# A two-layer kernel: keys' diagonal blocks copied by ScalarE, the triangular inverse on VectorE alone, scatters, loads and batch norm moved

### Which function is being tuned?

```python
# layer 0, delta rule: chunks of C = 32, 4 heads of 32
att = where(tri, 0, -(kb @ k.T))                 # (b, h, n, 32, 32)
for i in range(1, 32):                           # the inverse, row by row
    att[..., i, :i] += einsum('j,jk->k', att[..., i, :], att)[:i]
att += eye
u, w = att @ v, att @ kb
def step(S, (q_i, k_i, u_i, w_i)):               # the scan, 16 steps of a sequence
    local = where(strict, 0, q_i @ k_i.T)
    u_adj = u_i - w_i @ S
    return S + k_i.T @ u_adj, q_i @ S + local @ u_adj
fir_s, fir_l = dwconv(v, 3 taps), dwconv(v, 31 taps)
# layer 0, experts
top_w, top_i = top_k(xn @ gate_w + gate_b, 2)    # of 8
out = sum_e combine[:, e] * (gelu(xn @ w1[e] + b1[e]) @ w2[e] + b2[e]) + shared
# layer 1, product keys
xn = (x - mean) * rsqrt(var + EPS) * gamma + beta     # batch norm over all tokens
sim = keys . (xn @ w_q.T); top 8 of each half, top 8 of the 64 sums, 8 heads
out = sum sigmoid(score) * gelu(x . down[i]) * up[i]
```

### What was edited?

Twelve scatters in place of 24 stand ahead of the first key product, the others follow later products. The queue asks for the first four expert weights ahead of a wait instead of after it, and each sequence's keys are stored ahead of its Gram blocks. All four heads of the inverse are VectorE's. The store of the inverse and the loads for steps 0 and 1 no longer wait for each other. ScalarE copies the four diagonal blocks of a step's keys into buffers that GpSimd has cleared once; GpSimd's spread is gone. TensorE's and ScalarE's last expert tile ahead of the scan comes after the first step's product. ScalarE applies the batch norm.

```diff
-SCAT0 = 24
+SCAT0 = 12
 # ScalarE, layer 1
+            def bn_apply(b, r):
+                act.wait_ge(S("bn_v"), NB + 4)
+                act.activation(xb[:, r, :], xT[:, seq(b)], ACT.Identity, scale=bnc[:, 2:3],
+                               bias=bnc[:, 3:4]).then_inc(S("xb_ready"), 1)
...
+                    if h == 5 and q == 1 and not final(b):
+                        bn_apply(b + 1, 1 - r)
 # VectorE, layer 1
-            def bn_apply(b, r):
-                dve.tensor_scalar(xb[:, r, :], xT[:, seq(b)], bnc[:, 2:3], bnc[:, 3:4], ALU.mult,
-                                  ALU.add).then_inc(S("xb_ready"), 1)
...
-                if q == 1 and not final(b):
-                    bn_apply(b + 1, 1 - r)
 # SyncE's queue
+            def turned_out(b):
+                r = b % 2
+                sp.wait_ge(S("k_turned"), b + 1 + CREDIT)
+                sp.dma_start(klv_d[:, b * NCH:(b + 1) * NCH, 0, :], kt[:, r]).then_inc(S(f"cst_out{r}"), 16)
...
-                sp.wait_ge(S("k_turned"), b + 1 + CREDIT)
-                sp.dma_start(klv_d[:, b * NCH:(b + 1) * NCH, 0, :], kt[:, r]).then_inc(S(f"cst_out{r}"), 16)
             for b in range(NB):
                 if b == NB - 1:
                     sp.wait_ge(S("route"), ROUTED)
                     sp.wait_ge(S("scattered"), 16 * 2 * NT)
+                    for j in range(EWN):
+                        expert_of(j)
+                        weights_in(j)
                     sp.wait_ge(S("ya_mm"), NB + 1)
                     for j in range(EWN):
                         if j >= 2:
                             sp.wait_ge(S(f"ld_xg{j % 2}"), 16)
                         rows_in(j)
-                        expert_of(j)
-                        weights_in(j)
+                turned_out(b)
                 chunk_out(b)
 # GpSimd
+            pool.wait_ge(S("ya_mm"), NB + 1)
+            pool.memset(Kb[:, 0], 0.0).then_inc(S("scan_zero"), 1)
+            pool.memset(Kb[:, 1], 0.0).then_inc(S("scan_zero"), 1)
             pool.memset(Gb[1], 0.0).then_inc(S("scan_zero"), 1)
             pool.wait_ge(S("ld_att"), 16)
-            substitute(pool, slice(0, HP), S("subst"), RP[:, 0:HP * 256], 0)
...
-            def keys_spread(n):
-                pool.wait_ge(S(f"ld_lv{n % 2}"), 16 * (n // 2 + 1))
-                if n >= 2:
-                    pool.wait_ge(S("sc_kv"), n - 1)
-                pool.tensor_tensor(
-                    Kb[:, n % 2].rearrange("p b (h c) -> p b h c", h=H),
-                    kl[:, n % 2, :, 0:C].unsqueeze(2).to_broadcast([P, NB, H, C]),
-                    blocks4.unsqueeze(1).to_broadcast([P, NB, H, C]), ALU.mult).then_inc(S("sc_k"), 1)
...
-            for n in range(NCH):
-                keys_spread(n)
 # TensorE
-                if j > 0:
+                if j > 0 and j < NTB - 1:
                     tile_out(j - 1, pb[4])
-            tile_out(NTB - 1, pb[4])
...
-            pe.wait_ge(S("he_ready"), MB * NTB)
+            tile_out(NTB - 2, pb[4])
             step_m(0, 0)
+            tile_out(NTB - 1, pb[4])
 # ScalarE, scan
+            def keys_spread(n):
+
+                act.wait_ge(S(f"ld_lv{n % 2}"), 16 * (n // 2 + 1))
+                if n >= 2:
+                    act.wait_ge(S("sc_kv"), n - 1)
+                for h in range(H):
+                    at = slice(h * C, (h + 1) * C)
+                    op = act.activation(Kb[at, n % 2, :, at], kl[at, n % 2, :, 0:C], ACT.Copy)
+                op.then_inc(S("sc_k"), 1)
+            act.wait_ge(S("scan_zero"), 6)
+            keys_spread(0)
             m_back(0)
+            tile_back(NTB - 1, pb[4])
+            keys_spread(1)
             m_back(1)
...
                 tile_part(n, 1)
+                if n + 2 < NCH:
+                    keys_spread(n + 2)
                 tile_part(n, 2)
 # VectorE, inverse
-            substitute(dve, slice(HP, H), S("subst_v"), RT[:, 0:(H - HP) * 256], 0)
+            substitute(dve, slice(0, H), S("subst_v"), RP[:, 0:H * 256], 0)
```

More of the change, by code:

```diff
@@ L302, in over_stages @@
             body(NB + 1, 1, False, False, True, False)
-        HP = 2
         diag = RA[:, :].rearrange("p (h x) -> p h x", h=H)[:, :, 0:C * C:C + 1]
@@ L664, in tile @@
                     output(b, q, r)
+            bn_apply(0, 0)
             scores_in(0, 0, 0)
@@ L713, in vector_layer1 @@
             dve.tensor_tensor(bnc[:, 3:4], col("bbeta"), bnc[:, 3:4], ALU.subtract).then_inc(S("bn_v"), 1)
-            dve.wait_ge(S("bn_v"), NB + 4)
             def top(b, q):
@@ L790, in tile @@
                 weigh_hidden(b, q, r)
-            bn_apply(0, 0)
             picks(0, 0)
@@ L901, in _ @@
                 if j == 2:
-                    sp.wait_ge(S("scan_zero"), 3)
+                    sp.wait_ge(S("scan_zero"), 5)
                     values_in(0, 0)
@@ L975, in _ @@
             pool.memset(Vb[:, 1], 0.0).then_inc(S("scan_zero"), 1)
+            pool.wait_ge(S("ya_mm"), NB + 1)
+            pool.memset(Kb[:, 0], 0.0).then_inc(S("scan_zero"), 1)
+            pool.memset(Kb[:, 1], 0.0).then_inc(S("scan_zero"), 1)
             pool.memset(Gb[1], 0.0).then_inc(S("scan_zero"), 1)
             pool.wait_ge(S("ld_att"), 16)
-            pool.wait_ge(S("beta_in"), 16)
-            substitute(pool, slice(0, HP), S("subst"), RP[:, 0:HP * 256], 0)
-            pool.wait_ge(S("inv_ready"), 2)
-            pool.dma_start(inv_d, att[:, :, :, :]).then_inc(S("inv_out"), 16)
             pool.memset(Gb[0], 0.0).then_inc(S("scan_zero"), 1)
[L984 to L991, removed]
-            def keys_spread(n):
-                pool.wait_ge(S(f"ld_lv{n % 2}"), 16 * (n // 2 + 1))
-                if n >= 2:
-                    pool.wait_ge(S("sc_kv"), n - 1)
-                pool.tensor_tensor(
-                    Kb[:, n % 2].rearrange("p b (h c) -> p b h c", h=H),
-                    kl[:, n % 2, :, 0:C].unsqueeze(2).to_broadcast([P, NB, H, C]),
-                    blocks4.unsqueeze(1).to_broadcast([P, NB, H, C]), ALU.mult).then_inc(S("sc_k"), 1)
             def gathers(n):
@@ L1011, in _ @@
             pool.wait_ge(S("ya_mm"), NB + 1)
-            for n in range(NCH):
-                keys_spread(n)
+            pool.wait_ge(S("inv_ready"), 1)
+            pool.dma_start(inv_d, att[:, :, :, :]).then_inc(S("inv_out"), 16)
+            pool.wait_ge(S("scan_zero"), 6)
+            pool.wait_ge(S("inv_out"), 16)
+            inv_n = inv_d.rearrange("(b n) h i j -> n h i b j", b=NB)
+            for h in range(H):
+                pool.dma_start(Gb[0][h * C:(h + 1) * C, :, h * C:(h + 1) * C], inv_n[0, h]).then_inc(S("inv_out"), 16)
+            for h in range(H):
+                pool.dma_start(Gb[1][h * C:(h + 1) * C, :, h * C:(h + 1) * C], inv_n[1, h]).then_inc(S("inv_in1"), 16)
+            pool.wait_ge(S("inv_out"), 80)
+            pool.wait_ge(S("inv_in1"), 64)
             pool.wait_ge(S("ys_out0"), 16 * ((NTL + 1) // 2))
@@ L1190, in _ @@
                 tile_hidden(j, 2 * (j % 2))
-                if j > 0:
+                if j > 0 and j < NTB - 1:
                     tile_out(j - 1, pb[4])
-            tile_out(NTB - 1, pb[4])
             def step_m(n, r):
-                if n < 2:
-                    pe.wait_ge(S("inv_out"), 16 + 64 * (n + 1))
+                if n == 0:
+                    pe.wait_ge(S("inv_out"), 80)
+                elif n == 1:
+                    pe.wait_ge(S("inv_in1"), 64)
                 else:
@@ L1494, in _ @@
                     tile_back(j - 1, pb[4])
-            tile_back(NTB - 1, pb[4])
             def tile_part(n, at):
@@ L1809, in _ @@
             dve.wait_ge(S("beta_in"), 16)
-            substitute(dve, slice(HP, H), S("subst_v"), RT[:, 0:(H - HP) * 256], 0)
+            substitute(dve, slice(0, H), S("subst_v"), RP[:, 0:H * 256], 0)
             for b in range(EARLY, NB):
                 early_taps(b)
-            dve.wait_ge(S("inv_ready"), 2)
+            dve.wait_ge(S("inv_ready"), 1)
             dve.memset(Sb, 0.0).then_inc(S("sc_sb"), 1)
```

### What did one profiled run look like?

One profiled execution on the slowest core, in us unless ns is written; L12 is line 12 of the kernel. 1 busy time (PEld: TensorE's weight loads), 2 busy tenths in 40 slices (PEclk: granted clock), 3 DMA queues, 4 the chain that ended last, 5 costly groups with the idle time before them and its releaser, 6 DMA issues.

```text
span 1471.6 us, 21887 instructions
## 1 busy us (share of the span) xinstructions
PE 1166.6 (79%) x6730; PEld 923.5 (63%) x6730; DVE 1213.0 (82%) x2326; ACT 810.3 (55%) x1164; POOL 838.8 (57%) x549
## 2 busy tenths in 40 slices
PE   3967998678798889988865888778877778778863
PEld 2435666567698888755544565566666667666663
DVE  5395998699699999977765455899999999999995
ACT  2575684234232222355544444787767777777753
POOL 0057562299321111277730002899989999999994
PEclk9987897689689999988867999999989989999986
DMA  7002332746644444111120000000000000000001
GB/s 250 4 33 59 83 79 53 207 118 170 182 107 108 111 112 99 31 40 42 50 93 1 1 0 1 1 1 1 1 1 0 0 1 0 0 0 1 1 1 57
DMA packets 176385, 77.17 MB, mean 52 GB/s; under 512 B 111389, under 2 KB 166566, under 8 KB 175910
## 3 DMA queue, kind: packets, MB, share of 16 engines
q1 hardware_dynamic: 171802, 65.39, 17.5%
q0 software_dynamic: 4496, 10.76, 2.4%
HBM read 49.04 MB, written 27.07 MB: 52 GB/s over the span
## 4 chain that ended last, share of the span: by engine, by line
DVE 34%; PE 31%; issue 11%; POOL 11%; ACT 7%; DMA 2%; SPq 1%; DVEq 1%; ACTq 0%; POOLq 0%
DVE RF L1843 10%; DVE RW L786 7%; PE bank L552 5%; ACT bank L654 4%; POOL xs_d L955 3%; PE bank L539 3%; DVE RP L758 3%; PE bank L1280 3%; DVE RP L755 2%; POOL RA L323 2%; POOL RP L319 2%; PE bank L529 2%; PE bank L482 2%; DVE RP L764 2%; PE bank L1297 1%
## 5 line engine op out<-in xcount | busy, mean ns | idle before, releaser
L440 POOL TENSOR_TENSOR RW<-RW 128x1024 f32<-128x1024 f32 x256 | 495.0, 1970 | 174.8 <-ACT RW L636 142.7
L786 DVE SCALAR_TENSOR_TENSOR RW<-RW,RP,bank 128x1024 f32<-128x1024 f32 x256 | 313.4, 1277 | 25.1 <-ACT bank L654 24.7
L654 ACT ACTIVATE bank<-RW 128x1024 f32<-128x1024 f32 x256 | 260.3, 1026 | 62.9 <-DVE RW L786 50.5
L552 PEld LDWEIGHTS bank<-con,RW 128*128 128x128 f32 x2048 | 243.4, 148 | 69.0 <-issue 36.7
L552 PE MATMUL bank<-con,RW 128*128 128x128 f32 x2048 | 268.4, 285 | 20.2 <-DVE RW L786 16.4
L1843 DVE SCALAR_TENSOR_TENSOR RF<-RV,small,RF 128x512 f32<-128x512 f32 x208 | 182.3, 877 | 6.3
L539 PE MATMUL bank<-RK 128*128 128x128 f32 x512 | 87.7, 341 | 87.8 <-DVE RK L774 87.8
L539 PEld LDWEIGHTS bank<-RK 128*128 128x128 f32 x512 | 80.5, 247 | 111.8 <-issue 84.1
L997 POOL TENSOR_TENSOR RW<-RH,con 128x1024 f32<-128x1024 f32 x16 | 39.3, 2461 | 161.6 <-PE bank L1226 157.6
L1009 POOL DMA_INDIRECT RK<-ys_d,slot x64 | 70.9, 1108 | 53.2 <-DMA ys_d<-RH 29.0
L1173 PE MATMUL bank<-RH,RW 128*128 128x256 f32 x312 | 88.0, 432 | 13.5 <-issue 13.5
(11 more groups left out here) (265 smaller groups left out, 2328.4 us busy)
## 6 DMA issues: line engine op xcount, KB each, us to landing
RW<-in_w SPq DMA_DIRECT2D x78, 256.0 KB, 3.0
xs_d<-RS SPq DMA_DIRECT2D x1, 4992.0 KB, 17.5
RH<-xs_d SPq DMA_DIRECT2D x39, 128.0 KB, 3.0
ys_d<-RH SPq DMA_DIRECT2D x39, 128.0 KB, 2.9
klv_d<-RA SPq DMA_DIRECT2D x8, 512.0 KB, 5.9
RH<-klv_d SPq DMA_DIRECT2D x16, 256.0 KB, 3.5
RA<-in_x SPq DMA_DIRECT2D x4, 512.0 KB, 6.0
gram_d<-RA SPq DMA_DIRECT2D x8, 256.0 KB, 3.5
```

Of the source, the lines that this page charges most:

```text
L440: pool.tensor_tensor(Z[:, h].rearrange("p (i j) -> p i j", i=NK), sim[:, q % 2, h, 0, :].unsqueeze(2).to_broadcast([P, NK, NK]), sim[:, q ...
L552: mm = pe.matmul(pb[2 + e // 4][:, (e % 4) * P:(e % 4 + 1) * P], Z[:, h, e * P:(e + 1) * P], ident, start=(h == 0 and e % 4 == 0), stop=(h ...
L654: act.activation(SG[:, h % RING, :], Z[:, h, :], ACT.Sigmoid).then_inc(S("sg_done"), 1)
L786: dve.scalar_tensor_tensor(Z[:, h, :], Z[:, h, :], t8[:, q % 2, h, 7:8], SG[:, h % RING, :], ALU.is_ge, ALU.mult).then_inc(S("mk_done"), 1)
```

### What were the times without the change?

| what | us |
|---|---|
| median of 3 runs | 1467.53 |
| the profiled execution, its own time | 1473.44 |
| its span | 1471.6 |
| busy: TensorE, VectorE, ScalarE, GpSimd | 1166.6, 1213.0, 810.3, 838.8 |
| first stage, the part after routing | about 85 to 271 |
| Gram blocks back, start and end | 283.1 to 292.3 |
| inverse: VectorE's heads, GpSimd's heads | 292.4 to 363.8, 292.4 to 368.2 |
| VectorE's FIR taps between inverse and scan | 363.7 to 391.3 |
| TensorE's last expert product ahead of the scan starts | 380.4 (2.59 long) |
| scan, distance of two steps (VectorE's state product at 406.94, 421.11, 435.28) | 14.2 |
| ScalarE, one 128x256 gelu of an expert tile | 0.472 |
| GpSimd, one spread of keys (128x1024, 16 of them) | 2.461 |
| layer 1, 1000 to 1200: VectorE, GpSimd, ScalarE busy | 190.5, 185.2, 152.1 |

### Faster or slower?

The kernel now needs 3.6% less time.

| kernel | median, us (runs) | ratio to before, 95% interval |
|---|---|---|
| before | 1467.78 (4 runs, 1465.45 to 1475.61) | |
| after | 1416.77 (4 runs, 1412.30 to 1418.17) | 0.9638 (0.9596 to 0.968) |

The kernel is 51.0 us, 3.6%, faster. The profiled execution of after has a span of 1414.4 us, 57.2 us less than that of before; some 6 us of this come from the profiled run of before, which at 1473.44 us lies 5.7 us above its median.

What follows compares the result with a forecast made beforehand. It took VectorE to set the scan's step, with TensorE becoming the second bound. Its terms, 9 (first stage) + 9 (inverse) + 24 (scan) + 2 (batch norm), summed to 44 us, giving 1423.5 us, range 1404 to 1442 us.

Steps and rivals of the forecast that it cites:

- The main cause, the scan: Scan: with GpSimd's spreads gone, VectorE's step falls from 14.2 to 12.4 us; largest term, counted as 24 us.
- TensorE as the second bound: Scan: TensorE needs nearly 12 us a step, so of up to 30 us only 24 are counted.
- the 2.0 that the prediction had read for the taps: Scan: taps at 0.78 us each alone against 1.00 beside a spread, 2.0 us a step.
- its 12.4: Scan: VectorE's step in us once GpSimd's spreads are gone, in place of 14.2.
- up to 30: Scan: most that 15 steps could gain without GpSimd's spreads, in us; 24 of it counted.
- a sinking one had been feared: Scan, way to slower: ScalarE's copies lengthen each step's chain by 1.6 us, TensorE's clock sinks; 1485 us, slower 0.03.
- ScalarE's four copies: Scan: some 0.4 us each, by 472 ns for 256 columns; they fit into ScalarE's idle time.
- The first stage: Start: 12 of 24 scatters moved behind later products; first key product up to 15 us earlier, counted as 9 us.
- The stretch between stage and scan: Inverse and earlier keys' copy: TensorE is at expert tiles until 383 us, so only 9 us counted.
- The inverse's price: Inverse, all four heads on VectorE alone: about 60 us instead of 76, at 1.12 ns an element.
- only the wait up to GpSimd's spread and a little of the loading falls away: Ahead of the scan: with expert tiles until 383 us, the wait to 389.97 us and some loading go, 9 us.
- The batch norm: Batch norm: its eight applications leave a VectorE that is 95% busy, counted as 2 us.

### Why was the prediction right, and which stretch it mis-sized?

It had said 1423.5 us, 44 us faster, in a range of 1404 to 1442; measured were 1416.77 us, 51 us faster.

"First state" and "last state" are the first and the last transposition of the scan's state on VectorE, 14 steps apart.

**The main cause, the scan, was right: GpSimd's product holds up VectorE's taps.** It was counted as 24 us; from the first to the last state the scan went from 197.1 to 171.2 us, 25.9 us, and the 208 FIR taps from 182.3 to 156.1 us, 26.2 us. With the spreads alone back on GpSimd the kernel took 1438.5 us and the scan 199.2 us. With ScalarE's copies kept and a product on GpSimd that nobody reads, it took 1444.5 us, 27.7 us more than after. One tap in a step then took 2.7 us in place of 0.76, the one that came while GpSimd's product ran; in one such step that product took 2.36 us and the tap ended 0.55 us after it. So it isn't the keys' path but the product itself. The Trainium skill, "SBUF — State Buffer", section "Who interferes with whom", says that a VectorE instruction with two SBUF inputs contends with a GpSimd instruction that reads SBUF; its section "Summary: rules for kernel authors" says that the one of the two that is issued second is fully blocked until the other finishes. The trace agrees: the taps in the scan read both inputs from SBUF, 751 ns each alone and 877 on average beside the spreads. The taps behind the inverse, whose second input is PSUM, took 0.73 us in the kernel before while a 6.3 us product of GpSimd (from 361.95 us) ran:

```profile
366.37 0.73 DVE L1803 SCALAR_TENSOR_TENSOR RF<-RV,small,bank 128x512 f32<-128x512 f32 x1
```

**TensorE as the second bound: not seen to cost anything.** The prediction took 6 of its 30 us off for it. In after TensorE is busy for 169.6 of the 171.2 us from first to last state, so it has no room, but VectorE doesn't wait for it once in them: the step became 12.2 us, which is 14.2 less the 2.0 that the prediction had read for the taps (its 12.4 is 0.2 more than its own terms give). That 24 came so near to 25.9 is in part luck: the hold-up was 1.85 us a step in the mean of 14 steps, where "up to 30" had 2.0 in 15. TensorE's granted clock in the scan, 0.88 to 0.97 before, rose to 1.00 (400 to 550 us in both), where a sinking one had been feared. ScalarE's four copies, 0.41 us each, fitted, as was forecast: they add 26.2 us of busy time, and ScalarE still waited 30.7 us for the state's transposition (57.2 before).

**The first stage, right.** Counted as 9 us, it ended 9.7 us sooner; with the 24 scatters put back alone it ended 9.3 us later and the kernel took 1425.0 us, 8.2 us more. VectorE was busy for 49.9 of the 50 us from 100 us on, against 33.2 before.

**The stretch between stage and scan was mis-sized: counted as 9 us, it gave 13.9.** The inverse's price was right: 60 us were forecast for VectorE alone, 62.3 measured, with the first scaling at 1.08 ns an element (4.42 us for 4,096). What failed was the step "only the wait up to GpSimd's spread and a little of the loading falls away". Of the 13.9 us, 11.2 lie between TensorE's first product of the scan and the first state (383.49 to 406.46 us before, 371.16 to 382.92 after). The wait for the spread was 5.3 us of them. The larger part, left out of the sum, is TensorE's clock: before, the four products ahead of the first state started 3.4 us apart, in after 1.8 us apart, which is 4 x 1.6 = 6.5 us. The remainder partly cancels: the first product itself is 1.8 us shorter, and the last tile, moved behind it, takes some 2 us. In the timeline of TensorE in the kernel before:

```profile
383.49 3.65 PE L1206 MATMUL bank<-RH,RT 128*128 128x64 f32 x16 [0.46 <-issue]
392.44 3.65 PE L1216 MATMUL bank<-RS,RW 128*128 128x64 f32 x16 [5.30 <-POOL RW L997]
395.88 3.62 PE L1226 MATMUL bank<-RS,RW 128*128 128x64 f32 x16
399.29 3.62 PE L1206 MATMUL bank<-RH,RW 128*128 128x64 f32 x16
402.70 3.62 PE L1235 MATMUL bank<-RK,RP 128*128 128x64 f32 x16
```

and in the kernel after:

```profile
375.46 1.97 PE L1211 MATMUL bank<-RS,RW 128*128 128x64 f32 x16
377.26 1.95 PE L1221 MATMUL bank<-RS,RW 128*128 128x64 f32 x16
379.05 1.95 PE L1201 MATMUL bank<-RH,RW 128*128 128x64 f32 x16
380.84 1.95 PE L1230 MATMUL bank<-RK,RP 128*128 128x64 f32 x16
```

The granted clock of before in these stretches (third value from the end; the first value behind the length is TensorE's busy time):

```profile
377.00:380.00 3.00, 0.98 (x9) 0.78 (x8) 2.93 (x5) 1.66 (x5) 1.82 (x4) 1.00 1.03 310
384.00:392.00 8.00, 3.14 (x15) 2.95 (x14) 7.70 (x12) 0.60 (x1) 4.01 (x5) 0.50 0.73 167
392.00:412.00 20.00, 19.56 (x87) 19.23 (x88) 6.59 (x10) 1.29 (x4) 4.93 (x3) 0.50 0.21 40
```

The clock was already at 0.50, the lower of its two levels (1.2 in place of 2.4 GHz), ahead of the wait for the spread: TensorE had been busy for 1.0 us of the 3 from 377 on, and its product at 383.49 took 3.65 us too. So the half-clock stretch can't be put down to the spread's wait alone.

The other 2.7 of the 13.9 us are the expert tiles, which TensorE finished that much sooner behind the first stage. This part isn't firm: where TensorE's work up to the scan is the same as in after, with the batch norm back on VectorE or the spreads on GpSimd, the first state came at 380.8 and 377.8 us in place of 382.9.

Nor was the inverse what brought the scan forward: with two heads back on GpSimd alone the first state came 1.0 us later and the kernel took 1420.3 us, 3.6 us more. Finished sooner, the inverse is stored while the last expert tiles load; the DMA share is 0.99 for 10 us, a tile's rows come 4.7 us late, and behind that TensorE's granted clock is 0.50 from 351 to 357 us. With the queue's old order alone (expert weights behind the wait, keys behind the Gram blocks) the first state came 0.3 us later. Neither shift is clear of the 5 us by which the first state varies where TensorE's work up to it is the same. Which share of the 13.9 us belongs to which part, or to the last tile's place behind the first product, wasn't separated.

**The batch norm: counted as 2 us, not shown apart from noise.** Back on VectorE it cost 1.8 us in the median, with overlapping ranges, and its loop (the product keys of layer 1, first to last sigmoid) took 514.1 us against 506.6 to 513.9 in six kernels with it on ScalarE. Each of its applications took 1.55 us in the median on VectorE beside GpSimd, and 0.54 us the one time that GpSimd was idle; the Trainium skill, "SBUF — State Buffer", section "Who interferes with whom", counts `tensor_scalar`, which this is, among the operations that can take the ports shared with GpSimd and then contend with it, and the trace agrees with 1.55 against 0.54 us. ScalarE takes 0.80 us for one, 6.4 us for all, and VectorE then waits longer for ScalarE's sigmoids, 34.2 us in place of 21.9: the 12.0 us that it is spared mostly turn into waiting.

**The rest.** The median gain is 7 us over the forecast sum. By the traces 4.9 of them are the mis-sized stretch, 1.9 the scan and 0.7 the first stage. Another 7.8 us that the profiled runs show behind the scan is mostly no effect of the change: nearly equal work there took 836 to 851 us in eight kernels.

### What carries over to other kernels?

A short GpSimd product beside a VectorE that is the bound and reads two SBUF inputs costs most of its own length on VectorE, whatever it is for: products of 2.46 us in the mean cost 1.9 to 2.0 us a step here, 26 to 28 us in all. Price it so, and give such a copy to ScalarE when that engine has the time, even as four pieces. A result that is ready earlier also moves its transfers: look what they will run beside. And where idle time of TensorE goes, look for a half-clock stretch beside it in the trace, as it may be the larger part: 6.5 us against a wait of 5.3 here.

### What else the runs showed

ScalarE's copies on 32 partitions by 256 elements took 410 ns, more than the 383 ns of one on 128 partitions by 256 elements from PSUM: a quarter of the partitions bought no time, though the copies differ in their source too. VectorE alone did four heads of the inverse in 62.3 us, where it and GpSimd with two heads each took 71.4 and 75.8 us: shared between the two, this work ran slower than on one.
